# Expert weights stored in contiguous quarters, two norms moved to VectorE, and sort constants loaded early, in a transformer and mixture-of-experts kernel on one core

## The chip, the cores and the metric

The kernel runs on one core of one Trainium2 chip. The metric is the device time of one execution in microseconds (us). The kernel before takes 1711.59 us, the median of 3 runs (1709.83 to 1712.92).

## The reference

The input is x of shape (4, 1024, 128) in float32. Two layers follow each other; both are "sandwich" layers, with one norm ahead and one behind.

```python
# layer 1: causal attention, 16 heads of 8, rotary positions, projection
x = x + layernorm(attention(layernorm(x)))
# layer 2: attention without a mask, then a mixture of 8 experts (top 1)
h = layernorm(x)
x2 = h + (attention(layernorm(h)*ln1_g + ln1_b) @ wo + bo)
hn2 = layernorm(x2)*ln2_g + ln2_b
idx = argmax(hn2 @ gate_w + gate_b)            # one expert for a token
mid = relu(hn2 @ w1[idx] + b1[idx])            # 512 inner units
y   = mid @ w2[idx] + b2[idx]
x = x + layernorm(x2 + y)
```

## The kernel before, in words

The batch has four elements; with two layers that makes eight iterations (i = 0 to 7) of attention. `plan()` writes one list of items (stats, norm, side, cut, out, load, max and so on); each engine walks the same list and takes its own items, in that order, and semaphores tie them together. What each engine does is therefore fixed ahead, in the order of the list.

The program has four blocks, with a barrier of all engines between them.

1. The first block (L326 to L353) loads constants through SyncE's queue, clears the tiles KALL, QALL and VG, and at its end writes the constant rows `row_fills` (KALL<-KRR, L336) by two DMAs of two partitions each. SyncE does not wait for these two to land.
2. The attention block holds all eight iterations. It opens with a chain in which nothing overlaps: statistics of the first input on VectorE (L810, L816), the reciprocal deviation on GpSimd (L938, L939), the norm itself on GpSimd (L950, eight instructions of 128x128), then transposes on TensorE. It closes with a like chain for the last batch element: stats, reciprocal deviation and norm (Y<-RES, L950), transposes, gate logits, and the choice of an expert (OH).
3. The sort block (L1005 to L1078): TensorE counts tokens by expert with the constant matrices BF (L1022), VectorE works out where each token goes, and GpSimd scatters 32 groups of 128 tokens to DRAM (L1078). Meanwhile SyncE's queue loads the token rows (TOK, twelve DMAs), and then all experts' weights into the tile W (L1015): w1, w2 (eight DMAs), b2, b1 (eight DMAs of 2 KB). The block ends when all of it has landed.
4. The expert block: 40 tiles of 128 sorted tokens, in rounds of 10 (two rounds written out, two in a hardware loop). For a tile, TensorE transposes the tokens (pX, L1246), multiplies by the four quarters of w1 (pH, L1257) and by the four of w2 (pY, L1267); every float32 matmul is two passes in the profile, except the transpose. ScalarE applies the relu (L1232). VectorE's order for one tile is: `add` (L1150, which waits for pY and is three tiles behind), `bias` (L1180), `stats` (L1162), `fetch` (L1155, the copy WS<-W that brings the next expert's 1156 columns), `norm` (L1166, four tiles behind; it waits for GpSimd's reciprocal deviation), `aggregate` (L1174), `finish` (L1186). GpSimd's order is: wait for `finish`, then `inverse` (L1197 adds epsilon, L1200 is the power), then `send` (L1209, an indirect DMA to the output). At the start of a round VectorE reads the experts' numbers into registers (`look_up`, L1141).

In the tile W, the 512 inner units of an expert are numbered so that unit p*4+f belongs to quarter f and partition p. So the weights of one quarter of w1 stand 4 elements apart in a row, and the 128 columns that TensorE loads for L1257 are read with that step:

```python
w_f = WS[:, u % DEEP, 0:F].rearrange("c (p f) -> c f p", f=NF)[:, f, :]
last = nc.tensor.matmul(pH[:, u % 2, f * P:(f + 1) * P], w_f, XTS[:, u % 2, :], ...)
```

## Time and profile before

| what | us |
|---|---|
| median of 3 runs | 1711.59 |
| the profiled execution | 1703.45 |
| its span, first to last instruction | 1701.6 |
| PE busy / DVE busy / ACT busy / POOL busy | 1411.0 / 1163.1 / 970.3 / 524.8 |

PE is TensorE, PEld its weight loads, DVE VectorE, ACT ScalarE, POOL GpSimd, SP SyncE; a q behind a name is that engine's queue or sequencer. Times in the rows are in us from the start of the span, unless marked ns. L12 is line 12 of the kernel before. PEclk is the clock granted to TensorE, as a share of its full speed (1.00 is 2.4 GHz, 0.50 is 1.2 GHz). In a row, "idle before" or square brackets give the time in which the engine stood still ahead of the instruction, and what ended it. The profiled execution is 8.1 us shorter than the median of the three runs; differences are worked out on the profile and carried over to the median.

### The profile page before, as it was taken

How to read it: one execution, taken by the hardware profiler on the slowest of the kernel's cores; microseconds unless marked ns; L12 is line 12 of the kernel's file. 1: busy time of each engine (PE TensorE's matmuls, PEld its weight loads, DVE VectorE, ACT ScalarE, POOL GpSimd, SP SyncE). 2: the span in 40 equal slices, each digit the busy share in tenths (PEclk: the TensorE clock that was granted, in tenths of full speed). 3: DMA queues.
4: the chain of work that ended last, by engine and by line, in shares of the span. 5: the costliest groups of instructions: out<-in, count | busy, mean ns of one | idle time of the engine just before them, and what ended most of it. 6: DMA issues, size and time to landing. Idle time of an engine off the chain costs nothing. (4 is left out here: it accounts for less than half of the span.)

```text
span 1701.6 us, 25757 instructions
## 1 busy us (share of the span) xinstructions
PE 1411.0 (83%) x9452; PEld 693.1 (41%) x9452; DVE 1163.1 (68%) x1734; ACT 970.3 (57%) x2014; POOL 524.8 (31%) x712
## 2 busy tenths in 40 slices
PE   3399989889997988889998899989999998510997
PEld 1144544444443443333333333333333333110997
DVE  3467767776776678678887788868888884030665
ACT  0045765665565665567776677766777777400443
POOL 4124233524345351412022230311200130045567
PEclk9569999999998998889999999999999999855999
DMA  2331322212313121333131311212112000149331
GB/s 74 94 81 63 96 69 66 89 65 77 119 60 90 57 87 48 90 111 134 50 131 49 101 55 39 77 40 76 51 39 65 28 39 14 53 135 301 103 92 42
DMA packets 64152, 133.95 MB, mean 79 GB/s; under 512 B 8779, under 2 KB 39886, under 8 KB 59648
## 3 DMA queue, kind: packets, MB, share of 16 engines
q1 hardware_dynamic: 60704, 123.95, 23.7%
q0 software_dynamic: 3328, 8.41, 1.4%
q8 instruction: 73, 1.20, 0.3%
q14 instruction: 47, 0.39, 0.1%
HBM read 80.28 MB, written 59.28 MB: 82 GB/s over the span
## 5 line engine op out<-in xcount | busy, mean ns | idle before, releaser
L765 DVE TENSOR_REDUCE NM<-slot 128x2 f32<-128x1024 f32 (+2 forms) x896 | 955.0, 1106 | 276.4 <-PE slot L540 171.7
L732 ACT ACTIVATE PT<-stb 128x512 f32<-128x512 f32 x1664 | 861.7, 583 | 437.1 <-PE stb L642 433.0
L642 PE MATMUL stb<-QALL,KALL 64*128 64x512 f32 (+3 forms) x1792 | 595.7, 434 | 10.8 <-ACT PT L732 8.8
L540 PE MATMUL slot<-KALL,QALL 62*128 62x512 f32 (+3 forms) x1792 | 478.9, 453 | 102.3 <-DVE NM L765 71.0
L615 PE MATMUL OB<-PT,VG 128*32 128x512 f32 (+3 forms) x3584 | 447.3, 579 | 12.7 <-POOL PT L916 12.6
L642 PEld LDWEIGHTS stb<-QALL,KALL 64*128 64x128 f32 x1792 | 288.7, 193 | 329.9 <-ACT PT L732 247.1
L540 PEld LDWEIGHTS slot<-KALL,QALL 62*128 62x128 f32 x1792 | 212.3, 194 | 297.9 <-DVE NM L765 172.8
L877 POOL TENSOR_SCALAR NMP<-NM 128x16 fp32r<-128x16 f32 x64 | 13.0, 203 | 535.5 <-DVE NM L773 388.5
L916 POOL TENSOR_SCALAR_AFFINE_SELECT PT<-PT 128x512 f32<-128x512 f32 x128 | 79.5, 635 | 206.4 <-ACT PT L732 206.0
L615 PEld LDWEIGHTS OB<-PT,VG 128*32 128x32 f32 x3584 | 75.6, 110 | 140.3 <-issue 116.4
L547 PE MATMUL slot<-MASKS,IDB 64*128 64x128 bf16 (+1 forms) x1024 | 88.8, 220 | 0.0
L1257 PE MATMUL pH<-XTS,WS 128*128 128x128 f32 x320 | 81.3, 399 | 0.0
L1232 ACT ACTIVATE MID<-pH,WS 128x128 f32<-128x128 f32 x160 | 45.6, 368 | 62.2 <-PE pH L1257 62.2
L1257 PEld LDWEIGHTS pH<-XTS,WS 128*128 128x128 f32 x320 | 77.7, 328 | 0.2 <-ACT XTS L1223 0.2
L1155 DVE COPY WS<-W 128x1156 f32 x40 | 29.8, 745 | 49.3 <-issue 49.3
L938 POOL TENSOR_SCALAR rstd<-mv 128x8 f32<-128x8 f32 x20 | 5.1, 253 | 181.1 <-DVE mv L816 181.1
L1246 PE MATMUL pX<-CONST,XS 128*128 128x128 f32 x40 | 11.5, 287 | 57.4 <-DMA XS<-sorted_scratch 57.4
L683 ACT COPY NMT<-slot 32x128 f32<-32x128 f32 x64 | 15.7, 246 | 69.8 <-PE slot L556 69.7
L877 POOL TENSOR_SCALAR parts<-T 128x1024 fp32r<-128x1024 f32 x14 | 14.6, 1045 | 121.4 <-DMA q_scratch<-parts 91.4
L573 PE MATMUL slot<-XT,CONST 128*128 128x512 f32 x96 | 50.8, 660 | 1.1 <-ACT XT L705 1.1
L1223 ACT COPY XTS<-pX 128x128 f32<-128x128 f32 x40 | 11.2, 280 | 70.4 <-PE pX L1246 70.4
L547 PEld LDWEIGHTS slot<-MASKS,IDB 64*128 64x128 bf16 x1024 | 41.6, 102 | 20.6 <-issue 10.1
(107 smaller groups left out, 931.6 us busy)
## 6 DMA issues: line engine op xcount, KB each, us to landing
KALL<-k_scratch SPq DMA_DIRECT2D x64, 256.0 KB
QALL<-q_scratch SPq DMA_DIRECT2D x128, 128.0 KB
heads_scratch<-OT SPq DMA_DIRECT2D x32, 512.0 KB, 2.9
q_scratch<-parts SPq DMA_DIRECT2D x32, 256.0 KB
sorted_scratch<-in_no_token SPq DMA_DIRECT2D x8, 962.5 KB
XS<-sorted_scratch SPq DMA_DIRECT2D x40, 192.5 KB, 2.5
k_scratch<-parts SPq DMA_DIRECT2D x14, 512.0 KB
NUM<-heads_scratch SPq DMA_DIRECT2D x8, 512.0 KB, 5.2
```

The costliest lines, as they stand in the source:

```text
L540: last = nc.tensor.matmul(slot(it)[:, HALF * s:HALF * s + keys], QALL[lo:lo + MROW, g, qt // 4, pp, qt % 4 * P:(qt % 4 + 1) * P], KALL[lo: ...
L547: last = nc.tensor.matmul(slot(it)[:, HALF * s + at + skip:HALF * s + at + P], IDB2[lo:lo + RG, n], MASKS[lo:lo + RG, 0, n, skip:], start= ...
L573: last = nc.tensor.matmul(o[:, c:c + HALF], wgt[f"{name}{layer}"], XT[:, c:c + HALF], start=True, stop=True)
L615: done = nc.tensor.matmul(OB[32 * j:32 * j + 32, off:HALF], VG[g][:, kt, j, :], PT[:, n % 2, j, at:at + HALF - off], start=first and p == ...
L642: last = nc.tensor.matmul(o[:, col:col + HALF - off], KALL[lo:lo + KROWS, g, pp, kt * P:(kt + 1) * P], QALL[lo:lo + KROWS, g, half, pp, of ...
L732: nc.scalar.activation(PT[:, n % 2, j, 0:width_of(pieces)], stb[:, m % 3, 0:width_of(pieces)], ACT.Exp, scale=SCALE).then_inc(exp_done[n % ...
L765: emptied(nc.vector.tensor_reduce(NM[:, half, c // HALF, at::8], slot(it)[:].rearrange("p (s k) -> p s k", s=2)[:, :, 0:keys], AX.X, ALU.m ...
L877: return nc.gpsimd.tensor_scalar(dst, src, 1.0, 0.0, ALU.mult, ALU.add)
L916: last = nc.gpsimd.affine_select(cols, cols, [[0, HG], [1, P]], ALU.is_ge, 0.0, base=0, channel_multiplier=-1)
L1155: nc.vector.tensor_copy(WS[:, u % DEEP, :], W[:, bass.ds(experts[u], 1), :].rearrange("p o w -> p (o w)"))\
L1232: last = nc.scalar.activation(MID[:, u % 2, f * P:(f + 1) * P], pH[:, u % 2, f * P:(f + 1) * P], ACT.Relu, bias=WS[:, u % DEEP, at:at + 1])
L1257: last = nc.tensor.matmul(pH[:, u % 2, f * P:(f + 1) * P], w_f, XTS[:, u % 2, :], start=True, stop=True)
```

## The change

Three edits, in one program.

- The inner units are numbered f*128+p. A quarter's weights of w1 are then contiguous in W, and L1257 reads 128 neighbouring columns. The rows of w2 follow the same numbering: a partition then gets its four rows from four places in DRAM (four pieces of 512 B where it was one of 2 KB). The bias b1, which was loaded by eight DMAs of 4 elements to a partition, is loaded in the first block as 32 rows of 128 (B1R), turned by one TensorE transpose, copied by ScalarE into B1T, and copied by ScalarE into W at the start of the sort block.
- The first norm of all (iteration 0, "n1") and the last (iteration 7, "moe") are done by VectorE instead of GpSimd, with the same eight instructions each.
- BF and IDS, the constants of the sort, are loaded at the end of the first block instead of the start of the sort block.

```diff
@@ -239,6 +239,10 @@
         pos8 = sb("pos8", [P, NT, 8], U32)
         pos8f = sb("pos8f", [P, NT, 8])
         OHB = sb("OHB", [P, NT, E])
+        B1R = sb("B1R", [E * F // P, P])
+        B1T = sb("B1T", [P, E * F // P])
+        BF = sb("BF", [P, 2, P])
+        IDS = sb("IDS", [P, B * NT], U32)
         OH = sb("OH", [P, B, NT * E])
         BQ1, BQS, BK1, BKS, BQ2, BK2, G1, B1, G2, B2 = range(10)
 
@@ -248,6 +252,7 @@
         s_tokens = [sem(f"s_tokens{b}") for b in range(B)]
         s_before, s_sorted, w_in, counted, placed = (
             sem(n) for n in ("s_before", "s_sorted", "w_in", "counted", "placed"))
+        b1_in, b1_turned, b1_done = sem("b1_in"), sem("b1_turned"), sem("b1_done")
         s_cleared = sem("s_cleared")
 
 
@@ -334,6 +339,9 @@
                 sp.wait_ge(s_rows, 2)
                 for dst, src in row_fills:
                     sp.dma_start(dst, src).then_inc(s_fill, 16)
+                sp.dma_start(B1R[:], b1.rearrange("e (f p) -> (e f) p", p=P)).then_inc(b1_in, 16)
+                sp.dma_start(BF[:], before).then_inc(s_before, 16)
+                sp.dma_start(IDS[:], token_ids).then_inc(s_before, 16)
                 sp.wait_ge(s_load, 16 * len(loads))
 
             @block.vector
@@ -344,6 +352,17 @@
                 dve.wait_ge(s_late, 16 * len(late_loads))
                 nc.vector.tensor_copy(KRR[:], KRB[:]).then_inc(s_rows, 1)
                 nc.vector.tensor_copy(IDB2[:], IDF2[:]).then_inc(s_init, 1)
+
+            @block.tensor
+            def _(pe):
+                pe.wait_ge(s_load, 16 * len(loads))
+                pe.wait_ge(b1_in, 16)
+                nc.tensor.transpose(slots[0][:, 0:E * F // P], B1R[:], idf[0:E * F // P, 0:E * F // P]).then_inc(b1_turned, 1)
+
+            @block.scalar
+            def _(act):
+                act.wait_ge(b1_turned, 1)
+                nc.scalar.copy(B1T[:], slots[0][:, 0:E * F // P]).then_inc(b1_done, 1)
 
             @block.gpsimd
             def _(pool):
@@ -815,6 +834,13 @@
                         for t in range(NT):
                             last = nc.vector.bn_aggr(mv[:, t, :], st6[:, t, :])
                         last.then_inc(stats_done, 1)
+                    elif kind == "norm" and it[1:] in ((0, "n1"), (N_IT - 1, "moe")):
+                        which = it[2]
+                        dve.wait_ge(rstd_done, norms[it[1:]] + 1)
+                        for t in range(NT):
+                            last = nc.vector.tensor_scalar(norm_dst[which][:, t, :], norm_src[which][:, t, :],
+                                                           mv[:, t, 0:1], rstd[:, t:t + 1], ALU.subtract, ALU.mult)
+                        last.then_inc(norm_done, 1)
                     elif layer == 1 and kind == "side" and it[2] in ("q", "k", "qs", "ks"):
                         name = it[2]
                         wait_slot_full(dve, it)
@@ -937,7 +963,7 @@
                         pool.wait_ge(stats_done, norms[it[1:]] + 1)
                         link(nc.gpsimd.tensor_scalar(rstd[:, 0:NT], mv[:, 0:NT, 1], EPS, None, ALU.add))
                         nc.gpsimd.tensor_tensor(rstd[:, 0:NT], rstd[:, 0:NT], halfneg[:], ALU.pow).then_inc(rstd_done, 1)
-                    elif kind == "norm":
+                    elif kind == "norm" and it[1:] not in ((0, "n1"), (N_IT - 1, "moe")):
                         which = it[2]
                         pool.wait_ge(rstd_done, norms[it[1:]] + 1)
                         if which == "n1" and 0 < i <= B:
@@ -976,8 +1002,6 @@
         WIDE = F + F + C + NF
         W = sb("W", [P, E, WIDE], F32, moe)
         WS = sb("WS", [P, DEEP, WIDE], F32, moe)
-        BF = sb("BF", [P, 2, P], F32, moe)
-        IDS = sb("IDS", [P, B * NT], U32, moe)
         TOK = sb("TOK", [P, B * NT, ROW], F32, moe)
         ones = sb("ones", [P, B * NT], F32, moe)
         cnt = sb("cnt", [P, B * NT, E], F32, moe)
@@ -997,16 +1021,13 @@
         pR = moe.enter_context(nc.psum_tensor("pR", [P, 2, HALF], F32))
 
         w_loads = [(W[:, :, 0:F], w1.rearrange("e c f -> c e f"))]
-        w_loads += [(W[:, e, F:2 * F].rearrange("p (f c) -> p f c", f=NF), w2[e].rearrange("(p f) c -> p f c", f=NF))
+        w_loads += [(W[:, e, F:2 * F].rearrange("p (f c) -> p f c", f=NF), w2[e].rearrange("(f p) c -> p f c", f=NF))
                     for e in range(E)]
         w_loads += [(W[:, :, 2 * F:2 * F + C], b2.unsqueeze(0).to_broadcast([P, E, C]))]
-        w_loads += [(W[:, e, 2 * F + C:WIDE], b1[e].rearrange("(p f) -> p f", f=NF)) for e in range(E)]
 
         with nc.Block() as block:
             @block.sync
             def _(sp):
-                sp.dma_start(BF[:], before).then_inc(s_before, 16)
-                sp.dma_start(IDS[:], token_ids).then_inc(s_before, 16)
                 for b in range(B):
                     for n, src in enumerate((hn_d, xa_d, x1_d)):
                         sp.dma_start(TOK[:, b * NT:(b + 1) * NT, n * C:(n + 1) * C], src[b])\
@@ -1014,6 +1035,7 @@
                 for dst, src in w_loads:
                     sp.dma_start(dst, src).then_inc(w_in, 16)
                 sp.wait_ge(w_in, 16 * len(w_loads))
+                sp.wait_ge(b1_done, 2)
 
             @block.tensor
             def _(pe):
@@ -1021,6 +1043,10 @@
                 for n in range(2):
                     nc.tensor.matmul(pR[:, n, 0:B * NT * E], BF[:, n, :], OH[:].rearrange("p b te -> p (b te)"),
                                      start=True, stop=True).then_inc(counted, 1)
+
+            @block.scalar
+            def _(act):
+                nc.scalar.copy(W[:, :, 2 * F + C:WIDE], B1T[:].rearrange("p (e f) -> p e f", f=F // P)).then_inc(b1_done, 1)
 
             @block.vector
             def _(dve):
@@ -1253,8 +1279,7 @@
                         pe.wait_ge(h_done, i * PER + u - 1)
                     for f in range(NF):
 
-                        w_f = WS[:, u % DEEP, 0:F].rearrange("c (p f) -> c f p", f=NF)[:, f, :]
-                        last = nc.tensor.matmul(pH[:, u % 2, f * P:(f + 1) * P], w_f, XTS[:, u % 2, :],
+                        last = nc.tensor.matmul(pH[:, u % 2, f * P:(f + 1) * P], WS[:, u % DEEP, f * P:(f + 1) * P], XTS[:, u % 2, :],
                                                 start=True, stop=True)
                     last.then_inc(h_full, 1)
```

SyncE's queue, at the end of the first block: the two row fills were the last, and now three loads stand behind them. Before:

```order
L333 DMA IDF<-in_consts 64x128 x4
L336 DMA KALL<-KRR 2x8x1024 x2
L326 UNCONDITIONAL_BRANCH
L418 UNCONDITIONAL_BRANCH
L513 DMA q_scratch<-parts 64x2x512 x4
```

And now:

```order
L338 DMA IDF<-in_consts 64x128 x4
L341 DMA KALL<-KRR 2x8x1024 x2
L342 DMA B1R<-in_b 32x128
L343 DMA BF<-in_before 128x256
L344 DMA IDS<-in_token_ids 128x32
L331 UNCONDITIONAL_BRANCH
L437 UNCONDITIONAL_BRANCH
L532 DMA q_scratch<-parts 64x2x512 x4
```

Three DMAs were added behind KALL<-KRR, ahead of the branch that leaves the block. ScalarE's first rows are, before (XT is the transposed first input, in the attention block):

```order
L657 UNCONDITIONAL_BRANCH
L705 ACT_TABLE_LOAD
L705 COPY XT<-slot 128x1024
L409 CAST parts<-T 128x1024
```

And now, where B1T is the turned bias and still in the first block:

```order
L362 UNCONDITIONAL_BRANCH
L365 ACT_TABLE_LOAD
L365 COPY B1T<-slot 128x32
L331 UNCONDITIONAL_BRANCH
L676 UNCONDITIONAL_BRANCH
L724 COPY XT<-slot 128x1024
L428 CAST parts<-T 128x1024
```

ScalarE had nothing to do in the first block, and now leaves it only after the copy of B1T. SyncE's queue in the sort block, before (behind the rows of TOK):

```order
L1008 DMA BF<-in_before 128x256
L1009 DMA IDS<-in_token_ids 128x32
L1012 DMA TOK<-hn_scratch 128x8x128
...
L1015 DMA W<-in_w 128x8x512
L1015 DMA W<-in_w 128x512 x8
L1015 DMA W<-in_b 128x8x128
L1015 DMA W<-in_b 128x4 x8
```

And now:

```order
L1033 DMA TOK<-hn_scratch 128x8x128
...
L1036 DMA W<-in_w 128x8x512
L1036 DMA W<-in_w 128x4x128 x8
L1036 DMA W<-in_b 128x8x128
```

Two loads at the front and eight at the end are gone, and each of the eight w2 loads has four pieces to a partition.

## Rows read from the trace of the kernel before

**Rows 1.** Busy time by stretch: window, length, each engine, PEclk, DMA share, GB/s.

```profile
1600.00:1640.00 40.00, 40.00 (x239) 40.00 (x239) 27.49 (x99) 18.18 (x70) 27.93 (x43) 1.00 0.33 92
```

**Rows 2.** The chain that ended last, in the expert block: start, length, work.

```profile
1622.12 1.86 PE pH L1257 x8
1623.98 0.89 PE pY L1267 x8
...
1624.98 1.86 PE pH L1257 x8
```

**Rows 3.** Groups by line, 1600 to 1680: busy us, mean ns, idle before.

```profile
L1257 PEld LDWEIGHTS pH<-XTS,WS 128*128 128x128 f32 x224 | 54.5, 327 | 0.0
...
L1267 PEld LDWEIGHTS pY<-WS,MID 128*128 128x128 f32 x224 | 27.7, 194 | 0.0
```

**Rows 4.** Timeline, VectorE and GpSimd, just after a round starts: start, length.

```profile
1660.28 0.29 DVE L1150 TENSOR_TENSOR YS<-pY,XS 128x128 f32<-128x128 f32 x1 [1.91 <-issue]
...
1661.56 0.34 DVE L1166 TENSOR_SCALAR YS<-YS,mv,rstd 128x128 f32<-128x128 f32 x1
...
1662.79 0.74 DVE L1155 COPY WS<-W 128x1156 f32 x1
1662.80 1.17 POOL L1200 TENSOR_TENSOR rstd<-rstd,halfneg 128x1 f32<-128x1 f32 x1
1664.07 0.35 DVE L1166 TENSOR_SCALAR YS<-YS,mv,rstd 128x128 f32<-128x128 f32 x1 [0.54 <-POOL rstd L1200]
```

**Rows 5.** Timeline, the same engines, one round earlier.

```profile
1632.75 0.34 DVE L1166 TENSOR_SCALAR YS<-YS,mv,rstd 128x128 f32<-128x128 f32 x1
...
1633.87 1.05 POOL L1200 TENSOR_TENSOR rstd<-rstd,halfneg 128x1 f32<-128x1 f32 x1
...
1634.13 0.74 DVE L1155 COPY WS<-W 128x1156 f32 x1
...
1635.02 0.35 DVE L1166 TENSOR_SCALAR YS<-YS,mv,rstd 128x128 f32<-128x128 f32 x1
```

**Rows 6.** Timeline of GpSimd in the drain, where no fetch runs.

```profile
1690.67 0.57 POOL L1200 TENSOR_TENSOR rstd<-rstd,halfneg 128x1 f32<-128x1 f32 x1
...
1692.78 0.57 POOL L1200 TENSOR_TENSOR rstd<-rstd,halfneg 128x1 f32<-128x1 f32 x1
```

**Rows 7.** Timeline, the end of the first block: SyncE's queue and VectorE.

```profile
14.09 1.53 SPq L336 DMA_DIRECT2D KALL<-KRR  x2
...
16.72 1.64 DVE L810 BATCH_NORM_STATS2 st<-XIN 128x6 f32<-128x128 f32 x8 [2.46 <-PEq L354]
```

**Rows 8.** Busy time by stretch, just behind the two row fills' issue.

```profile
15.70:20.80 5.10, 0.00 (x0) 0.00 (x0) 2.28 (x16) 1.28 (x1) 1.58 (x2) 1.00 0.11 24
```

**Rows 9.** The chain at the first expert tile: the landing of its tokens.

```profile
1572.98 2.44 DMA XS<-sorted_scratch
```

**Rows 10.** Timeline, ScalarE at the first tile.

```profile
1575.98 0.27 ACT L1223 COPY XTS<-pX 128x128 f32<-128x128 f32 x1 [69.91 <-PE pX L1246]
```

**Rows 11.** Timeline, GpSimd: the first norm.

```profile
21.27 6.23 POOL L950 TENSOR_SCALAR XH<-XIN,mv,rstd 128x128 f32<-128x128 f32 x8
```

**Rows 12.** Timeline of the sort block: TensorE's count, SyncE's last nine loads.

```profile
1516.00 2.07 PE L1022 MATMUL pR<-OH,BF 128*128 128x256 f32 x4 [6.23 <-DMA IDS<-in_token_ids]
...
1552.24 15.84 SPq L1015 DMA_DIRECT2D W<-in_b  x9
```

**Rows 13.** DMA issues of the sort block: size, us from issue to landing.

```profile
W<-in_b SPq DMA_DIRECT2D x1, 512.0 KB, 15.2
```

**Rows 14.** Waits of SyncE's queue, 1500 to 1573: total, times, longest.

```profile
SPq L1005 <- DMA W<-in_b: 3.4, 1, 3.4
```

**Rows 15.** DMA queue 1, 1517 to 1527: packets, MB, share of engines.

```profile
q1 hardware_dynamic: 5828, 2.94, 114.7%
```

**Rows 16.** DMA queue 1, 1545 to 1559: the same columns.

```profile
q1 hardware_dynamic: 1476, 2.86, 58.8%
```

**Rows 17.** Timeline, TensorE at half clock.

```profile
1506.21 3.55 PE L587 MATMUL slot<-CONST,T 128*128 128x8 f32 x16 [1.39 <-ACT T L696]
```

## The prediction

> **What bounds the kernel now.** I read the busy time by stretch first, then the chain that ended last, then the timeline wherever the change touches something. The attention block is nearly untouched: the change acts in four places, each of which sets the end.
>
> The expert block. TensorE is busy 40.00 of 40 us and no other engine is over 28 [rows 1]. The chain runs through TensorE alone: from one tile's pH to the next is 2.86 us, of which 1.86 are pH, 0.89 pY, and 0.11 the transpose [rows 2]. pH and pY are both eight passes of 128x128; pH takes twice as long. The groups by line show where: a weight load of pH takes 327 ns, one of pY 194 [rows 3]. The difference between the two is the layout of what is loaded (128 columns with a step of 4 elements, against neighbours).
>
> The first block. SyncE issues the row fills last, from 14.09 to 15.62, and VectorE starts behind the barrier at 16.72 [rows 7], so block end and start are 1.1 us apart. In the attention block's opening chain the norm on GpSimd takes 6.23 us with everyone waiting [rows 11]; the last norm is the same eight instructions.
>
> The sort block. TensorE waits 6.23 us for IDS, but SyncE's queue is what ends the block: b1's eight loads are issued last (until 1552.24+15.84 = 1568.08) and the wait for them ends 3.4 us later, at 1571.5 [rows 12, 14].
>
> **The expert block, worked out.** With contiguous quarters I take a pH pass to cost what a pY pass does: 0.89 for eight. TensorE then needs 0.89+0.89+0.11 = 1.89 us for a tile instead of 2.86. It would save 39 us over 40 tiles, if nothing else became the bound. Something does.
>
> The loop between VectorE and GpSimd is the next one. `norm` waits for the power (L1200) on GpSimd, which comes after the `inverse` add; GpSimd starts that when `finish` and its own `send` are done. Look at a tile where TensorE doesn't hold VectorE up: at the start of a round VectorE is late by its register reads, so pY is there already. From one `norm` to the next is then 1664.07-1661.56 = 2.51 us, with `norm` waiting 0.54 for L1200 [rows 4]. L1200 took 1.17 us there, where it takes 0.57 with no fetch beside it [rows 6]: the copy WS<-W began at the same moment (1662.79, 0.74 us long). One round earlier the same stretch went 1635.02-1632.75 = 2.27, with L1200 ahead of the fetch by 0.26 and 1.05 long [rows 5]. In the drain, with no fetch at all, GpSimd's own cycle is 1692.50-1690.39 = 2.11 [rows 6]. So a tile costs between 2.11 and 2.51 us once TensorE steps back. I take 2.51, since the fetch is in every tile, and once `norm` has waited for L1200, GpSimd starts its next power well behind `norm`, just where the next fetch stands; 2.27 was seen once and right behind a delay. It might be 2.65, if L1200 had to run in full (0.57) behind each fetch.
>
> One thing is to be weighed here. L1200 at 1633.87 started before the fetch at 1634.13 and still took 1.05 instead of 0.57 us [rows 5, 6]. The Trainium skill, "SBUF — State Buffer", section "Who interferes with whom", says that a VectorE copy in a two-port mode and a GpSimd instruction take one shared pair of ports for a whole instruction, and that the one that starts first keeps it while the other waits. The trace agrees that they exclude each other, and disagrees on the order here. By that rule GpSimd, starting first, would never be held up, its cycle would be the drain's 2.11, and the sum below would come out 14.8 us lower.
>
> From 2.86 to 2.51 is 0.35 for a tile; three of the 40 are in the fill, so 37 x 0.35 = 13.0 us. Against it stands a cost that TensorE's slowness hides today: at a round's start VectorE reads registers for 1.91 us [rows 4]. Now TensorE has no gap there [rows 1]. In the new loop only the 0.54 that `norm` waits covers it, so each of three round starts costs 1.91-0.54 = 1.4, together 4.2. Net -8.8 us. Bounds: with 2.65, 7.8-4.2 = 3.6 saved; with 2.27, 21.8-4.2 = 17.6.
>
> **The rest of the layout edit.** w2's loads now have four packets of 512 B for each of 2 KB. A 512 B packet costs 32 ns of a DMA engine (10 us x 16 x 1.147, over 2.94 MB of the token loads' packets), a 2 KB packet 94 ns (14 us x 16 x 0.588, over 2.86 MB of w1's and w2's) [rows 15, 16]. For 2 MB that is 4096 x 32 = 131 instead of 1024 x 94 = 96 us of engines, 35/16 = +2.2 us in a stretch in which the engines are full. The end of b1's loads goes: b2 landed at 1552.24+15.2 = 1567.4 [rows 12, 13], the block's wait ended at 1571.5, so 4.1 go. Net -2, bounds 0 and -4. BF and IDS leave this block too: TensorE's 6.23 us wait shrinks by about two, and the scatter starts earlier; I count nothing, since the weight loads behind it end the block. ScalarE's copy of B1T into W runs beside these and is not waited for.
>
> **The first block.** This is what b1 costs. B1R is issued behind the two row fills and must have landed before TensorE transposes it and ScalarE copies it, and the barrier waits for ScalarE. The row fills hold 0.11 of 16 DMA engines, two engines, through 15.7 to 20.8 us [rows 8], though both were issued by 15.62: the second queued behind the first while fourteen engines stood idle. Today nobody waits for that. B1R, 32 rows over all engines, has rows on these two, so it lands at about 21.0. From landing to the end of ScalarE's copy, the first tile of the expert block gives 1575.98+0.27-1575.42 = 0.83 [rows 9, 10], so 21.8; the barrier's 1.1 makes 22.9 instead of 16.72: +6.2. Behind TensorE's and ScalarE's new waits stands nothing of their own, but every engine waits at the barrier. If B1R finds other engines, it lands 2.44 after its issue (as in [rows 9]): 15.6+2.44+0.83+1.1 = 20.0, +3.3. The BF and IDS loads are issued in that time for nothing.
>
> **The two norms.** On VectorE, `norm` of one 128x128 piece is 0.34 us long [rows 5]; eight in a row overlap. Statistics of eight such pieces take 1.64 [rows 7], eight full lengths 2.7. I take 2.1: 6.23-2.1 = -4.1 each, -8.2 for both (bounds -7.1 and -9.2). Nothing stands behind them on VectorE in either place, and the chain waits for them alone.
>
> **Sum.** +6.2 -8.2 -2.0 -8.8 = -12.8 us. The profiled execution of 1703.45 would be 1690.7, the median of 1711.59 goes to 1698.8.
>
> **The rivals.**
> - *pH is slow for another reason than its layout, and stays at 1.86.* The expert block then gives nothing: 1711.6+6.2-8.2-2.0 = 1707.6. Against it: same stretch, same clock, same number of columns, 327 against 194 ns in 224 loads each [rows 3]. This is what a page would have: the Trainium skill, "TensorE: Matmul & The Clock Gate", section "LDWEIGHTS (loading the stationary operand)", gives the time of a weight load by its number of columns alone. By that rule, the trace's two figures should be one.
> - *The loop finds the short pattern.* 2.27 for a tile: 8.9 us better, 1689.9. For it: the stretch at 1633 [rows 5]. Against: after 1661, `norm` waited 0.54 at once [rows 4].
> - *GpSimd is not held up by the fetch at all*, if its power always starts first. 2.11 for a tile [rows 6], 1684.0. Against: 1.05 at 1633.87 [rows 5]. This is the case of the rule on the ports above.
> - *B1R is not behind the row fills.* 2.9 us better: 1695.9.
> - *TensorE's clock falls: the way to slower.* The expert block ran at full clock with TensorE never idle [rows 1]. With 1.89 of work in 2.51 us it idles a quarter of the time, more at a round's start. At half clock a pass takes 3.55/16 = 0.22 [rows 17], the 17 passes of a tile 3.74: each such tile costs 1.23 more. Five of them give 1705. It gets slower than before by 0.2% from (12.8+3.4)/1.23, so 14 tiles of 40: 1716. Against: the same passes then come in less time than before, when the clock was granted in full.
>
> **How the numbers follow.** A measurement of this kernel tells about 0.2%, 3.4 us, from no change. Chances: my forecast 0.50 (by its own bounds 1692 to 1704), the short pattern 0.13, no hold-up at all 0.02, B1R unhindered 0.14, a few tiles at half clock 0.11, pH unchanged 0.05, half clock in 14 tiles or more 0.03, and 0.02 for what I don't see. The range 1686 to 1706 leaves out pH unchanged, the long half clock and 2.11. Faster by over 0.2% are all but the last two and half of "pH unchanged": 0.90; within 0.2% 0.06; slower 0.04.
>
> **What would show it.** In the profile of the changed kernel: pH's weight loads at 0.19 us; TensorE idle about 0.6 for a tile, waiting for fetched or y_used; a distance of 2.5 between tiles, L1200's successor over 1 us long; VectorE's first statistics at about 23 instead of 16.7; both norms at 2.1; the first expert tile about 2 us sooner after the last OH. I am wrong in size if the distance is 2.27 or less, or if the first block ends by 20.

## The result, and the profile after

The changed kernel takes 1699.26 us, the median of 4 runs (1697.53 to 1706.23), beside 1712.26 us for the kernel before on the same chip: a ratio of 0.9931 (95% interval 0.9906 to 0.9955). Measured again later, it took 1702.8 us, the median of 10 runs (1692.95 to 1706.93), beside 1710.96: 0.9951 (0.9929 to 0.9972). By the two ratios the change takes 8 to 12 us off. The prediction was 1698.8 us, from a sum of -12.8 us, with a range of 1686 to 1706. Both medians lie in it.

The profiled execution of the changed kernel took 1706.23 us, **longer** than the 1703.45 of before's profile. Read alone, the two profiles would say that the change costs 3 us. They show why it doesn't. The windows are of the middle of the attention block, which the change leaves alone. First before, then the changed kernel, then the profile of its second measurement (1692.95 us); the columns are window, length, the five engines' busy time, PEclk, DMA share and GB/s.

```profile
600.00:1100.00 500.00, 454.37 (x2723) 183.48 (x2719) 402.43 (x518) 339.15 (x659) 119.60 (x165) 0.96 0.24 80
```

```profile
600.00:1100.00 500.00, 457.49 (x2689) 183.63 (x2688) 393.30 (x496) 333.04 (x649) 112.27 (x155) 0.93 0.23 76
```

```profile
600.00:1100.00 500.00, 453.08 (x2750) 183.43 (x2751) 404.92 (x520) 341.27 (x664) 123.00 (x168) 0.96 0.25 81
```

TensorE's clock was granted less in the middle one, and every engine got less done. From the end of the first norm to the issue of the last OT to DRAM took 1442.3 us before, 1457.6 in the changed kernel's first profile, and 1444.6 in its second. Over the profiles of this study that stretch ran from 1442.3 to 1458.9 us, with nothing in it edited. What the change does has to be read block by block, and the whole from medians.

**Block by block**, worked out from the starts and ends in the profiles (us against before; for the changed kernel its first and its second profile):

| place | predicted | first | second |
|---|---|---|---|
| first statistics, 16.72 before | +6.2 | +6.0 | +6.0 |
| two norms, 6.23 each before | -8.2 | -8.2 | -8.2 |
| sort block, 59.2 before | -2.0 | -2.1 | -2.3 |
| expert block, 128.6 before | -8.8 | -7.5 | -7.9 |
| sum | -12.8 | -11.8 | -12.4 |

All four rows are set against one profile of before. For the sort block that is a weak base: e3_read_only (below), which has before's sort block unaltered, took 57.4 us there and not 59.2. Against it the sort block gives only 0.4 to 0.6 us. The block's gain is thus between 0.4 and 2.3 us, and the sum between -10.1 and -12.4.

The first block and the first norm (start, length, work), which answer to [rows 7, 11]:

```profile
14.04 1.54 SPq L341 DMA_DIRECT2D KALL<-KRR  x2
15.62 1.77 SPq L342 DMA_DIRECT2D B1R<-in_b  x1
17.44 1.89 SPq L343 DMA_DIRECT2D BF<-in_before  x1
19.38 0.64 SPq L344 DMA_DIRECT2D IDS<-in_token_ids  x1
...
21.93 0.18 ACT L365 COPY B1T<-slot 128x32 f32<-128x32 f32 x1 [19.84 <-PE slot L360]
22.75 1.64 DVE L829 BATCH_NORM_STATS2 st<-XIN 128x6 f32<-128x128 f32 x8 [8.54 <-PEq L373]
...
27.22 2.14 DVE L841 TENSOR_SCALAR XH<-XIN,mv,rstd 128x128 f32<-128x128 f32 x8 [2.15 <-POOL rstd L965]
```

B1R lands 5.9 us after its issue began, at 21.6; transposed and copied it is there at 22.1, and everyone starts 0.64 behind. The norm takes 2.14 us.

The expert block: two stretches to set beside [rows 1], then the weight loads from 1600 to 1680 (busy us, mean ns, idle before) beside [rows 3].

```profile
1600.00:1640.00 40.00, 30.39 (x243) 27.72 (x242) 28.99 (x104) 18.19 (x70) 34.00 (x45) 0.99 0.34 96
1640.00:1680.00 40.00, 33.92 (x263) 32.02 (x262) 28.53 (x104) 20.20 (x77) 33.99 (x44) 0.93 0.32 92
```

```profile
L1292 PEld LDWEIGHTS pY<-WS,MID 128*128 128x128 f32 x240 | 30.9, 201 | 0.0
L1282 PEld LDWEIGHTS pH<-XTS,WS 128*128 128x128 f32 x234 | 29.9, 200 | 20.3 <-ACT XTS L1249 9.4 <-issue 8.7 <-ACT MID L1258 2.0
```

A weight load of pH went from 327 to 200 ns. TensorE now idles a quarter of the time, and GpSimd went from 28 to 34 us of 40. The chain that ended last, in a steady stretch, where [rows 2] had TensorE alone:

```profile
1650.48 0.57 POOL rstd L1226
1651.04 0.20 issue
1651.24 0.65 POOL out_dram L1235
1651.89 0.41 issue
1652.30 0.82 POOL rstd L1223
...
1653.21 0.57 POOL rstd L1226
```

It is GpSimd and nothing else: power, send, epsilon addition, power. From one power to the next are 2.73 us, and GpSimd waits for nobody. The timeline of the same stretch says why it is 2.73 and not the 2.11 of the drain [rows 6]:

```profile
1651.15 0.35 DVE L1192 TENSOR_SCALAR YS<-YS,mv,rstd 128x128 f32<-128x128 f32 x1 [0.80 <-POOL rstd L1226]
1651.24 1.03 POOL L1235 DMA_INDIRECT out_dram<-YS,XS  x1 [0.20 <-issue]
...
1652.30 0.82 POOL L1223 TENSOR_TENSOR rstd<-mv,epsilon 128x1 f32<-128x1 f32 x1
...
1652.34 0.75 DVE L1181 COPY WS<-W 128x1156 f32 x1
...
1653.21 0.57 POOL L1226 TENSOR_TENSOR rstd<-rstd,halfneg 128x1 f32<-128x1 f32 x1
...
1653.88 0.35 DVE L1192 TENSOR_SCALAR YS<-YS,mv,rstd 128x128 f32<-128x128 f32 x1 [0.80 <-POOL rstd L1226]
```

The epsilon addition (L1223) is what the fetch holds up: 0.82 us where it takes 0.20 alone, as in the drain of the kernel before (L1197 there):

```profile
1692.50 0.20 POOL L1197 TENSOR_TENSOR rstd<-mv,epsilon 128x1 f32<-128x1 f32 x1
```

It is 0.82 and not 0.20 + 0.75 since it began 0.04 ahead of the fetch and ended 0.03 behind it. The power then runs free. 21 of the 39 distances between the norms are 2.73 or 2.74.

The sort block, SyncE's waits (total, times, longest), then the last of 32 scatters, beside [rows 12, 14]:

```profile
SPq L1028 <- DMA W<-in_b: 7.1, 1, 7.1
SPq L1028 <- PEq L1028: 3.9, 1, 3.9
```

```profile
1574.66 0.96 POOL L1104 DMA_INDIRECT sorted_scratch<-TOK,spoti  x1 [0.30 <-issue]
```

SyncE has its weights at 1578.4, and then stands 3.9 us at the barrier for someone else. GpSimd has issued its last scatter by 1575.6 and waits for it to land before it comes to the barrier.

### The profile page after: what moved, and what is told of

Read it like the earlier page. It is cut to its first block and busy times, and to the rows that moved or that the text cites. A ratio compares the mean times of both kernels' runs of the same rounds, so it can differ in the third digit from the quotient of the medians.

```text
span 1704.4 us, 25756 instructions
## 1 busy us (share of the span) xinstructions
PE 1398.5 (82%) x9453; PEld 664.5 (39%) x9453; DVE 1166.2 (68%) x1750; ACT 970.6 (57%) x2016; POOL 519.2 (30%) x696
## 5 line engine op out<-in xcount | busy, mean ns | idle before, releaser
L634 PE MATMUL OB<-PT,VG 128*32 128x512 f32 (+3 forms) x3584 | 452.9, 586 | 13.0 <-POOL PT L942 13.0
L1282 PE MATMUL pH<-XTS,WS 128*128 128x128 f32 x320 | 47.7, 296 | 18.2 <-ACT XTS L1249 9.1
L592 PE MATMUL slot<-XT,CONST 128*128 128x512 f32 x96 | 54.8, 706 | 1.1 <-ACT XT L724 1.1
L1282 PEld LDWEIGHTS pH<-XTS,WS 128*128 128x128 f32 x320 | 42.0, 205 | 23.6 <-ACT XTS L1249 11.9
```

The lines of the kernel that those rows point to most:

```text
L592: last = nc.tensor.matmul(o[:, c:c + HALF], wgt[f"{name}{layer}"], XT[:, c:c + HALF], start=True, stop=True)
L634: done = nc.tensor.matmul(OB[32 * j:32 * j + 32, off:HALF], VG[g][:, kt, j, :], PT[:, n % 2, j, at:at + HALF - off], start=first and p == ...
L1282: last = nc.tensor.matmul(pH[:, u % 2, f * P:(f + 1) * P], WS[:, u % DEEP, f * P:(f + 1) * P], XTS[:, u % 2, :], start=True, stop=True)
```

## The experiments

Times are medians; each ratio is to the kernel before, in runs on the same chip, with its 95% interval. The changed kernel is at 0.9931 and 0.9951. "Tile" is the commonest distance from norm to norm in the expert block. The diffs are shortened to the calls that change; names are cut down, and what else had to follow is said in words.

**Is it the column step? e2_step_read, e3_read_only.** One puts the old read into the changed kernel, the other the new read into the kernel before. In both, the units read don't match their bias or their rows of w2.

```diff
-  WS[:, u % DEEP, f * P:(f + 1) * P]
+  WS[:, u % DEEP, 0:F].rearrange("c (p f) -> c f p", f=NF)[:, f, :]
```

> The changed kernel, with pH's weights again read with a step of 4 elements; the inner units that a quarter reads are then not those its bias belongs to, so the output differs, and nothing else does. Theory: the step alone makes a weight load take 327 instead of 205 ns. TensorE sets the tile again: 2.86 us from tile to tile, no idle TensorE, the expert block 128 to 129 us instead of 121, the whole 7.5 us more than the changed kernel, 1707. Rival, that the gain came from the new places of w2 or b1 in W: the tile stays at 2.5 to 2.75 and the time within 3 us of the changed kernel.

> The kernel before, with one edit: pH's weights are read as 128 neighbouring columns. Loads, norms and constants stay as before; the inner units that a quarter reads are then not those of its bias and of w2, so the output differs. Theory: the expert block alone changes and falls by 7 to 8 us (128.6 to about 121), with 2.73 from tile to tile; the time is 7 to 9 us below the kernel before. Rival: part of the expert block's gain belongs to another edit, b1 or w2 in W; then it falls by less than 5.

Weight loads from 1600 to 1680, first e2_step_read, then e3_read_only:

```profile
L1282 PEld LDWEIGHTS pH<-XTS,WS 128*128 128x128 f32 x224 | 54.4, 327 | 0.0
```

```profile
L1257 PEld LDWEIGHTS pH<-XTS,WS 128*128 128x128 f32 x232 | 28.1, 191 | 24.2 <-ACT XTS L1223 13.5 <-issue 8.8 <-ACT MID L1232 1.9
```

The step alone makes 327 ns, its absence 191. With the step: tile 2.86, expert block 128.2 us, 1706.53 us, ratio 0.9982 (0.9960 to 1.0004). The read alone in the kernel before: tile 2.73, expert block 121.5, 1703.79 us, 0.9945 (0.9921 to 0.9969). The expert block of the changed kernel took 121.1 and 120.7 us, so all but at most 0.8 us of its gain is the read; b1's and w2's new places add nothing that shows.

**The norms. e4_norms_back.** GpSimd does both again.

```diff
-  elif kind == "norm" and it[1:] in ((0, "n1"), (N_IT - 1, "moe")):       # VectorE
+  elif kind == "norm" and it[1:] in ():
-  elif kind == "norm" and it[1:] not in ((0, "n1"), (N_IT - 1, "moe")):   # GpSimd
+  elif kind == "norm":
```

> The changed kernel, with both norms done by GpSimd again. Theory: each norm takes 6.23 instead of 2.14 us and everything waits for it, so 4.1 us for each come back: 8.2 us more than the changed kernel in the profile's two places, about 1707 in all. Rival: behind the first norm the attention block has slack that takes up part of it (a transfer or the first scratch writes are late anyway); then the time rises by some 4 us, and the distance from the norm to the first transposes' successors shrinks accordingly.

```profile
1514.79 6.26 POOL L976 TENSOR_SCALAR Y<-RES,mv,rstd 128x128 f32<-128x128 f32 x8
```

1710.26 us, ratio 0.9991 (0.9970 to 1.0012), so 7 to 10 us above the changed kernel; the intervals are too wide to tell the theory's 8.2 us from the rival's 4. From the last OT to the first TOK load are 43.5 us here and 39.2 and 39.6 in the two profiles of the changed kernel, so nothing absorbs the last norm. Behind the first one TensorE's transposes start 0.06 us after the norm's end here (33.44) as in the changed kernel (29.42). From the norm's end to the first write of q_scratch are then 17.4 us here and 18.8 in both of the changed kernel's profiles. Those 1.4 us lie mostly in TensorE's sixteen passes behind the transposes (8.54 us against 9.85), whose time moves from run to run (8.67 in e14_early_split, which has the norm on VectorE), so whether part of the first norm is absorbed stays open.

**The first block. e1_b1_early, e10_consts_early.** The load of B1R, and then all three new loads, are issued ahead of SyncE's wait for the row fills' source.

```diff
+                sp.dma_start(B1R[:], b1.rearrange("e (f p) -> (e f) p", p=P)).then_inc(b1_in, 16)
                 sp.wait_ge(s_rows, 2)
                 for dst, src in row_fills:
                     sp.dma_start(dst, src).then_inc(s_fill, 16)
-                sp.dma_start(B1R[:], b1.rearrange("e (f p) -> (e f) p", p=P)).then_inc(b1_in, 16)
                 sp.dma_start(BF[:], before).then_inc(s_before, 16)
```

> The changed kernel, with the load of B1R issued ahead of SyncE's wait for the row fills' source, so two DMAs earlier. Theory: the first block became 6 us longer because B1R, issued at 15.62, found the two DMA engines of the row fills occupied. Issued first, it lands about 2.4 us later, before the row fills have moved, and the first statistics start at 17 to 18 instead of 22.75: about 5 to 6 us less than the changed kernel, 1694. Rival: the 6 us are the chain of landing, transpose, copy and a longer barrier in themselves; then the start stays at 20 or later, and the gain is 3 us or less.

> The changed kernel, with all three new loads (B1R, BF, IDS) issued ahead of SyncE's wait for the row fills' source. The run with B1R alone moved showed the first statistics at 20.11 and not at 17: B1R had landed by 13.5, but BF and IDS were issued until 19.28, and SyncE meets the barrier only then. Theory: issue time on SyncE's queue is now what ends the block; in the 3.0 us in which SyncE waited for the rows the three fit but for 1.5 us or so, the row fills end at 15.5 to 17.5, and the first statistics start at 16.7 to 18.7, 4 to 6 us before the changed kernel's 22.75. Rival: the block ends on something that comes with the loads themselves (their landing, or the row fills pushed behind them); then it stays at 20 or later.

First e1_b1_early, then e10_consts_early:

```profile
13.86 0.18 ACT L365 COPY B1T<-slot 128x32 f32<-128x32 f32 x1 [11.77 <-PE slot L360]
...
15.54 1.77 SPq L343 DMA_DIRECT2D BF<-in_before  x1
...
17.36 1.92 SPq L344 DMA_DIRECT2D IDS<-in_token_ids  x1
...
20.11 1.65 DVE L829 BATCH_NORM_STATS2 st<-XIN 128x6 f32<-128x128 f32 x8 [5.97 <-PEq L373]
```

```profile
10.99 0.59 SPq L339 DMA_DIRECT2D B1R<-in_b  x1
11.62 0.41 SPq L340 DMA_DIRECT2D BF<-in_before  x1
12.08 0.43 SPq L341 DMA_DIRECT2D IDS<-in_token_ids  x1
...
14.03 1.54 SPq L344 DMA_DIRECT2D KALL<-KRR  x2
...
16.68 1.45 DVE L829 BATCH_NORM_STATS2 st<-XIN 128x6 f32<-128x128 f32 x7 [2.48 <-PEq L373]
```

With B1R early, B1T was ready at 14.0, and still everyone started at 20.11. The rival had this number, 20 or later, but not its cause: SyncE comes to the barrier only when it has issued BF and IDS, at 19.28. From issue to landing B1R took 3.1 us here and 2.5 in e10_consts_early, against 5.9 behind the row fills. With all three early the start is 16.68, before's 16.72: they fit whole into SyncE's wait for the rows. The issues themselves are shorter there, 0.41 to 0.59 us against 1.77 and 1.89 right behind the row fills. In total 1698.0 us, 0.9923 (0.9904 to 0.9943), and 1698.46 us, 0.9922 (0.9897 to 0.9948). The 6 us show in the profile's block; these medians alone are too wide to show them.

**The pieces of w2. e8_w2_pieces.** The loads take a partition's four rows as one piece of 2 KB again; the rows of w2 then don't match the units.

```diff
-  w2[e].rearrange("(f p) c -> p f c", f=NF)
+  w2[e].rearrange("(p f) c -> p f c", f=NF)
```

> The changed kernel, with w2 loaded as before, each partition's four rows as one piece of 2 KB instead of four of 512 B; the rows then don't match the units, so the output differs. Theory: 4096 packets of 512 B cost the DMA engines 35 us more than 1024 of 2 KB, over 16 engines 2.2 us at the end of the sort block, which ends when the weights have landed: 2.2 us less from the last OH to the first expert tile, and SyncE's issue of the nine loads back from 21.5 to 15 to 16 us. Rival: the issue on SyncE's queue or the scatter ends the block, and the pieces are free: within 0.5 us.

SyncE's waits at the end of its sort block, and its issue of the nine loads:

```profile
SPq L1028 <- DMA W<-in_b: 14.4, 1, 14.4
...
SPq L1028 <- PEq L1028: 5.1, 1, 5.1
```

```profile
1548.16 12.49 SPq L1036 DMA_DIRECT2D W<-in_w  x9
```

The issue takes 12.5 instead of 21.5 us and the weights land at 1575.8, 2.6 us sooner than in the changed kernel's first profile, at nearly the same start of the block. Yet the block is only 1.1 to 1.3 us shorter than in the changed kernel's two profiles (55.8 us; eleven profiles with the small pieces lie between 56.4 and 57.2), and SyncE waits for the barrier longer, 5.1 us against 3.9. From the end of the last scatter's issue to the end of the block are 5.8 us, against 6.7 to 7.7 in the eleven. So the landing of the scatter ends this block, and the small pieces cost by delaying that. Theory (2.2) and rival (within 0.5) both missed the size. 1700.28 us, 0.9940 (0.9919 to 0.9961).

**What sets 2.73 us. e6_fetch_last, e12_split_fetch, e5_root_act.** The fetch is moved behind finish; or its 1156 columns are divided, 512 on VectorE and 644 on ScalarE, which then reads the experts' numbers too at a round's start and waits for its own copy ahead of relu; or the reciprocal deviation is made elsewhere, and norm waits for VectorE's reciprocal instead of GpSimd's power.

```diff
-  [(add, 3), (bias, 1), (stats, 3), (fetch, 0), (grouped_in, 3), (norm, 4), (aggregate, 3), (finish, 4)]
+  [(add, 3), (bias, 1), (stats, 3), (grouped_in, 3), (norm, 4), (aggregate, 3), (finish, 4), (fetch, 0)]
```

```diff
 # VectorE's fetch
-  tensor_copy(WS[:, u % DEEP, :], W[:, expert, :])
+  tensor_copy(WS[:, u % DEEP, 0:F], W[:, expert, 0:F])
 # new, on ScalarE, behind relu
+  copy(WS[:, u % DEEP, F:WIDE], W[:, expert, F:WIDE])
```

```diff
 # GpSimd: two small additions into a tile of its own
-  rstd = mv + epsilon;  rstd = rstd ** -0.5
+  spare = epsilon + epsilon;  spare = spare + epsilon
 # ScalarE, then VectorE ahead of the fetch
+  rstd = Sqrt(mv + epsilon)
+  rstd = reciprocal(rstd)
 # VectorE, finish
+  dve.wait_ge(idle_done[1], i * PER + u + 1)
```

> The changed kernel, with VectorE's order for a tile changed: the fetch comes behind finish instead of ahead of norm. Theory: a fetch of 0.74 us that runs beside GpSimd's epsilon addition or power holds it up, and this sits on the way to norm. Behind finish the fetch falls first beside the wait of the send; the epsilon addition takes 0.2 again and the power 0.57, and the tile goes from 2.73 to about 2.4: some 10 us less than the changed kernel. Rival: fetch and GpSimd's two instructions exclude each other wherever they stand, since both start behind finish; GpSimd then waits for the end of the fetch at every tile (0.74 + 0.2 + 0.57 + norm and what is behind it), the tile stays at 2.7 or more and the time is the same or higher.

> The changed kernel, with the fetch of an expert's 1156 columns divided: VectorE copies the 512 of w1, ScalarE the other 644, and reads the experts' numbers for it at the start of a round. Theory: GpSimd is never idle in the steady pattern; its cycle is what it takes without a fetch, 2.11 us, plus what the fetch on VectorE holds it up, 0.62 of 0.74 us. With 512 columns (about 0.36 us) it loses 0.3 and the tile falls from 2.73 to about 2.4, unless ScalarE, which then has 1.42 + 0.7 = 2.1 us of work, comes late at a round's start; 8 to 12 us less than the changed kernel. Rival: GpSimd is slowed by whatever VectorE or ScalarE does in SBUF, and not by the fetch's own time; then the tile stays at 2.6 or more.

> The changed kernel, with the reciprocal deviation of an expert tile taken from GpSimd: ScalarE computes Sqrt(variance + epsilon), and VectorE its reciprocal, one column, ahead of the fetch. GpSimd does two small additions on a spare column instead, which VectorE's last operation of a tile waits for, so that GpSimd's instructions and the indirect DMA stay what they were but norm no longer waits for them. Theory: what sets the tile (2.73 us) is the way from finish over GpSimd's epsilon addition (0.82 with the fetch beside it), its power (0.57) and the norm. Without it VectorE's own work of some 2.0 to 2.3 us sets the tile; the expert block falls by 15 to 20 us against the changed kernel. Rival A, VectorE's own queue is the bound already: the reciprocal adds 0.1 us to a tile, and the time rises by some 4 us. Rival B, GpSimd's cycle with the send is the bound wherever norm waits (finish now waits for it): the tile stays at 2.5 to 2.7, no gain over 4 us.

A steady tile of e6_fetch_last, of e12_split_fetch and of e5_root_act, GpSimd's rows and the fetch:

```profile
1645.37 1.39 POOL L1235 DMA_INDIRECT out_dram<-YS,XS  x1 [0.20 <-issue]
...
1645.88 0.76 DVE L1181 COPY WS<-W 128x1156 f32 x1
...
1646.79 0.29 POOL L1223 TENSOR_TENSOR rstd<-mv,epsilon 128x1 f32<-128x1 f32 x1
```

```profile
1645.53 1.03 POOL L1236 DMA_INDIRECT out_dram<-YS,XS  x1 [0.19 <-issue]
...
1646.60 0.49 POOL L1224 TENSOR_TENSOR rstd<-mv,epsilon 128x1 f32<-128x1 f32 x1
...
1646.64 0.41 DVE L1182 COPY WS<-W 128x512 f32 x1
```

```profile
1645.10 1.37 POOL L1241 DMA_INDIRECT out_dram<-YS,XS  x1 [0.54 <-DVE YS L1219]
...
1646.77 0.19 POOL L1232 TENSOR_TENSOR spare<-spare,epsilon 128x1 f32<-128x1 f32 x1
...
1647.07 0.29 DVE L1219 TENSOR_TENSOR YS<-YS,XS 128x128 f32<-128x128 f32 x1 [0.38 <-POOL spare L1232]
```

The fetch at the end: tile 2.56, expert block 116.0 us, 1693.19 us, 0.9891 (0.9863 to 0.9919). The sign was right and the size too large: the fetch moved off the addition and onto the send, which grew from 1.03 to 1.39 us. GpSimd loses 0.36 there and 0.09 at the addition, 0.45 in place of 0.62.

The fetch divided: tile 2.40, as expected ("about 2.4"), expert block 109.0, 1688.11 us, 0.9877 (0.9852 to 0.9902). The fetch of 0.41 us makes the addition 0.49 long. With 0.75 us it was 0.82, without any 0.20. GpSimd pays for what is left of the fetch, and ScalarE's copy (0.74 us, the same tiles) costs it nothing.

The root elsewhere: tile 2.41, expert block 111.0, 1691.85 us, 0.9892 (0.9866 to 0.9917). That is between theory and rivals. GpSimd's chain was still closed, over finish, which waits for the idle additions (0.38 us), and the send, which waits for finish (0.54 us).

**Does another engine take over at 2.0? e13_root_free.** The last one without finish's wait, and with the three loads early.

```diff
 # finish
   dve.wait_ge(y_normed, i * PER + u + 1)
-  dve.wait_ge(idle_done[1], i * PER + u + 1)
```

> The changed kernel, with the three loads issued early, and the reciprocal deviation of a tile by ScalarE's square root and VectorE's reciprocal, GpSimd's two small additions left idle, and nobody waiting for them. In the run where finish waited for them, the steady tile was 2.41 us, made up of GpSimd's chain: send 1.37, the two additions 0.47, finish and the waits around it 0.57. Theory: without that wait GpSimd's chain has 0.5 us of slack, VectorE's own work of 2.0 to 2.1 us sets the tile, and TensorE's 2.1 is next to it; 0.3 us less for 30 or so tiles, 9 to 12 us, and 6 from the first block: 25 to 35 us less than the kernel before. Rival: finish is late for another reason, the send's 1.37 us (with the fetch inside) and GpSimd's start behind finish still chain; the tile stays at 2.3 to 2.4.

VectorE in a steady tile and at one where it waits:

```profile
1648.89 0.33 DVE L1198 TENSOR_SCALAR YS<-YS,mv,rstd 128x128 f32<-128x128 f32 x1
...
1650.79 0.34 DVE L1198 TENSOR_SCALAR YS<-YS,mv,rstd 128x128 f32<-128x128 f32 x1
...
1651.93 0.29 DVE L1178 TENSOR_TENSOR YS<-pY,XS 128x128 f32<-128x128 f32 x1 [0.47 <-PE pY L1302]
```

1677.74 us (1675.75 to 1678.62), ratio 0.9798 (0.9772 to 0.9824), the fastest of all: 33 us below the kernel before. Most tiles take 1.9 us, VectorE's eight operations without a gap; some take 2.1 to 2.6, where it waits for TensorE. The expert block is 106.6 us. GpSimd was the bound of the changed kernel at 2.73; with it out of the way VectorE sets 1.9, and TensorE is near behind.

**Do the gains add? e14_early_split, e15_changed_again.** The three loads early and the fetch divided, together; and the changed kernel once more.

> The changed kernel, with the three loads issued early and the fetch divided between VectorE and ScalarE: the two gains of the earlier runs together. Theory: they lie in different blocks and add, 22.75 to 16.7 in the first block (6 us) and a tile of 2.40 instead of 2.73 (about 12 us): 1681 to 1684, 28 us less than the kernel before. Rival: the 6 us of the first block are taken up in the attention block, as the small difference of the medians with the early loads suggested (1698.5 against 1699.3); then no more than the 1688 of the divided fetch alone, and the distance from the first norm to the last OT is longer by the same 6 us than in the other runs (1446 to 1461).

> The changed kernel itself, unaltered, so that the three others have it on the same chip. It should come out at 0.993 of the kernel before, as it did, with 22.75 for the first statistics, 57 us from the first TOK load to the first expert tile and 2.73 us for a steady tile, since nothing in these depends on the clock that was granted; the attention block between the norm and the last OT varies, by what the clock does, from 1446 to 1461 us.

1683.64 us, ratio 0.9838 (0.9804 to 0.9871): 4.5 us below the divided fetch alone in medians, 6.7 by the two ratios, whose intervals are 4 and 6 us wide to either side. First statistics start at 16.68, and the tile is 2.40. From the first norm's end to the last OT are 1453.3 us; that stretch strays too much to show 6 us. Early in the attention block they do show. Its first OT goes to DRAM, first in the changed kernel, then in e14_early_split, at

```profile
145.20 0.40 SPq L466 DMA_DIRECT2D heads_scratch<-OT  x1
```

```profile
137.58 0.40 SPq L467 DMA_DIRECT2D heads_scratch<-OT  x1
```

In the three profiles with all loads early it is at 136.7 to 137.6, in the seven with the late loads and VectorE's norm at 141.9 to 146.9. So the early start has not been used up some 110 us later, and all that is measured fits a plain sum of the two gains. The changed kernel again showed 22.73, 56.9 and 2.73.

## Why the prediction was right, and where it was not

The total came out right, and in part by luck: the read and the norms did what was forecast, but in the expert block two wrong terms nearly cancelled, in the sort block the cause was another, and the distance between tiles lies outside the bounds that the prediction gave it (2.27 to 2.65).

**pH's weight loads.** Predicted 0.19, measured 0.200; e2 and e3 show that the step is the whole cause. The Trainium skill, "TensorE: Matmul & The Clock Gate", section "LDWEIGHTS (loading the stationary operand)", has a load's time by its number of columns alone; 327 and 191 ns for the same 128 columns, in kernels that differ in the step alone, say that the number of columns alone does not give it: a step of 4 elements costs 0.13 us a load here. Other steps were not tried. The rival "pH unchanged" is refuted.

**The expert block, -8.8 against -7.5 and -7.9: two terms were wrong and nearly cancelled.** The tile was to be 2.51 and is 2.73. The 2.51 was read at a tile just behind a round's start [rows 4], while I set aside the 2.27 of [rows 5] for being behind a delay; so was the 2.51. There GpSimd was early relative to VectorE, and it was the power that met the fetch. When VectorE has caught up, its fetch starts 1.19 us behind norm (1652.34 - 1651.15) and GpSimd's epsilon addition 1.15 behind it. Norm and GpSimd's send both follow the end of the same power (1650.48 + 0.57 = 1651.05, by 0.10 and 0.19), so fetch and addition meet there at every tile. The steady loop could have been worked out from the trace of before by letting both engines start at one power's end: the fetch stood 1.23 behind its norm [rows 4], so 1.33 behind the power, and the addition 1692.50 - 1691.24 = 1.26 behind it in the drain [rows 6]. It saves 0.13 us a tile where I had 0.35. On the other side I had three round starts at +1.4 each. The distances from a round's start on are 3.73, 2.46, 2.60, 2.60 and 2.54 in the second of three: one long, and then four shorter than 2.73, because the delay moves the fetch off the addition. The three together cost 0.2 us more than as many steady tiles, not 4.2. And the first norm comes 1.4 us sooner in the block (11.7 against 13.1 us), where I had counted the tiles of the fill at nothing. The first to the last norm took 103.3 us and had taken 109.4; with the 1.4 these 6.1 make up the 7.5.

**The port.** I had the fetch and GpSimd's instructions excluding each other, whichever begins. For the addition this holds: 0.82 for 0.75 of fetch, 0.49 for 0.41. The send is held up less, 0.36 us by a fetch of 0.76 (e6_fetch_last). The sign "L1200's successor over 1 us long" did not come: the power took 0.57, and the addition was long instead. The addition began first by 0.04 and was held to the fetch's end. The rule of the Trainium skill, "SBUF — State Buffer", section "Who interferes with whom", that the one that starts first keeps the ports, does not come out in these spans; whether GpSimd takes the ports only some time after its span begins, no run here can tell. The rival made of it (2.11 for a tile) is refuted.

**The first block, +6.2 against +6.0.** The size was right for b1, again with terms that cancel: it landed at 21.6 for 21.0, transpose and copy took 0.5 instead of 0.83, and the barrier 0.64 instead of 1.1. That the row fills ahead of it delay the landing is shown by e1 and e10 (5.9 us against 3.1 and 2.5); that it is their two DMA engines is argued only. That BF and IDS are issued "for nothing" was right only in b1's shadow: e1 shows that they alone hold the start at 20.1.

**The norms, -8.2**, as measured at the two places. e4 gives them back, 7 to 10 us in the whole.

**The sort block, -2.0 against -2.1 and -2.3: right by sum, wrong by cause, and the sum itself is uncertain.** I let the weights' landing end the block, with +2.2 for the pieces and -4.1 for b1's tail. The waits of the changed kernel and e8 show the scatter's landing as the end. The first scatter begins 9.0 us into the block where it was 10.5, for BF and IDS are there, which I counted as nothing; and with whole pieces of w2 the block gains another 1.1 to 1.3, not 2.2. How much of before's 59.2 was b1's tail stays open: e3_read_only, with the same sort block as before, took 57.4, and there SyncE had its last load and still stood 3.5 us at the barrier, where it was 0.7 in before's profile. So even in the kernel before, the scatter can end this block.

**TensorE's clock.** The mechanism of that rival came about, its price didn't. The clock fell twice within the steady tiles of the changed kernel's first profile (the granted clock was 0.50 in the stretch 1639 to 1642 and 0.53 in 1666 to 1669, so at or near the lower level, 1.2 GHz), and in before's, whose TensorE never idles there, not once. Both falls come right behind a round's start: the long distances 3.73 and 3.82 end at 1638.2 and 1665.9. In the second profile it fell behind the same two round starts.

```profile
1666.08 1.98 PE L1282 MATMUL pH<-XTS,WS 128*128 128x128 f32 x8 [2.35 <-issue]
```

At 1666.1 pH took 1.98 and pY 1.88 us, and the norms were still 2.46 and 2.68 apart: TensorE had the room.

**The chances.** "Faster by over 0.2%", all but the last two and half of "pH unchanged", adds up to 0.925, not 0.90.

## What to carry to other kernels

Where two engines exclude each other and one waits for the other, start both at the event that releases them both and follow them round until the offset no longer moves; one tile of the trace shows a transient. After a bound is lifted, look at the chain of each remaining engine with what holds it up included, here 1.03 + 0.82 + 0.57 and the gaps. A load that is added to a block costs its landing and its issue on the queue, and its place ahead of or behind a wait of that queue can be worth all of it.

## What the hardware showed unexpectedly

- The issue of a small DMA on SyncE's queue took 0.41 to 0.59 us ahead of the two row fills, and 1.77 to 1.92 for each of the first two behind the two row fills, whichever loads they were.
- The indirect DMA on GpSimd is held up less by the fetch than the epsilon addition is: 0.36 us (1.03 to 1.39) against 0.62.
- At half clock a tile's pH took 1.98 us and its pY 1.88, for 1.13 and 1.06 at full.
